# Where the clamp for the growth is made: a rectifier on the clamped sum in PSUM in place of a clamp of the unclamped sum in SBUF

### What is the reference?

```python
A_bar = jnp.exp(d_c[..., None] * A)                       # A = -exp(A_log)
BX = d_c[..., None] * B_c[:, :, None, :] * x_c[..., None]
log_A_cum = jnp.cumsum(jnp.log(jnp.maximum(A_bar, EPS)), axis=1)
A_cum = jnp.exp(jnp.minimum(log_A_cum, LOG_CLAMP))
A_cum_sh = jnp.concatenate([jnp.ones_like(A_cum[:, :1]), A_cum[:, :-1]], axis=1)
wcum = jnp.cumsum(BX / jnp.maximum(A_cum_sh, EPS), axis=1)
h_chunk = A_cum * wcum / jnp.maximum(A_bar, EPS) + h[:, None] * A_cum
y_c = jnp.einsum('bls,blds->bld', C_c, h_chunk) + D_param * x_c
```

### Which lines change?

For each slot ScalarE makes `room = relu(23.03 - a * cum)` from `cum` in PSUM, before the decay, and the growth is `exp(23.03 - room)`. The product of the triangle with delta, its two evacuations into `total`, and GpSimd's clamps of it are taken out, with the waits for them.

```diff
-ROOM_POOL = (0, 1, 2, 3, 4, 5, 6, 7, 8, 9, 10, 11, 12, 13, 14, 15)
...
-            def limit_sum(t, s):
-
-                if s == ROOM_POOL[0]:
-                    pool.wait_ge(front_act, at(FRONT_ACT, t, "total1"))
-                user, old = before(t, s, 1)
-                if user is not None:
-                    pool.wait_ge(growth_ready, slot_at(user, old))
-                stand(pool)
-                nc.gpsimd.tensor_scalar(room[:, :], total[:, :], limit[:, s:s + 1], 0.0,
-                                        ALU.min, ALU.max).then_inc(limited, 1)
...
             def rooms(t, s):
 
-                if s == min(x for x in range(NS) if x not in ROOM_POOL):
-                    act.wait_ge(front_act, at(FRONT_ACT, t, "total1"))
+                act.wait_ge(cum_ready, slot_at(t, s))
                 user, old = before(t, s, 1)
                 if user is not None:
                     act.wait_ge(growth_ready, slot_at(user, old))
-                nc.scalar.activation(room[:, :], total[:, :], ACT.Relu, bias=ln_top, scale=neg_a[:, s:s + 1]).then_inc(room_ready, 1)
+                nc.scalar.activation(room[:, :], cum[s % 2][:, :], ACT.Relu, bias=ln_top, scale=neg_a[:, s:s + 1]).then_inc(room_ready, 1)
 
             def growths(t, s):
 
                 act.wait_ge(decay_ready, slot_at(t, s))
-                if s in ROOM_POOL:
-                    act.wait_ge(limited, room_at(t, s))
-                    nc.scalar.activation(cum[s % 2][:, :], room[:, :], ACT.Exp, scale=pos_a[:, s:s + 1]).then_inc(growth_ready, 1)
-                else:
-                    act.wait_ge(room_ready, room_at(t, s))
-                    nc.scalar.activation(cum[s % 2][:, :], room[:, :], ACT.Exp, bias=ln_top, scale=-1.0).then_inc(growth_ready, 1)
+                act.wait_ge(room_ready, slot_at(t, s))
+                nc.scalar.activation(cum[s % 2][:, :], room[:, :], ACT.Exp, bias=ln_top, scale=-1.0).then_inc(growth_ready, 1)
...
-                        if slot not in ROOM_POOL:
-                            rooms(ahead, slot)
+                        rooms(ahead, slot)
                         decays(ahead, slot)
...
             def norm_xnT(t):
-                prev = t.shift(-1)
+                ended = t.shift(-3)
                 pe.wait_ge(norm_dve, at(NORM_DVE, t, "xn"))
-                if prev is not None:
-                    pe.wait_ge(front_act, at(FRONT_ACT, prev, "total1"))
+                if ended is not None:
+                    pe.wait_ge(end_dve, at(END_DVE, ended, "x2"))
...
-            def front_total(t, h):
-
-                earlier = t.shift(-2)
-                pe.wait_ge(front_dve, at(FRONT_DVE, t, "delta"))
-                if h == 0:
-                    front_free(t, "total0")
-                elif earlier is not None:
-                    pe.wait_ge(end_dve, at(END_DVE, earlier, "x2"))
-                nc.tensor.matmul((fbank, ebank)[h][:, :], tri_before[:, :], delta[t.parity][:, h * HALF:(h + 1) * HALF],
-                                 start=True, stop=True).then_inc(front_pe, 1)
...
-                        if s == 13:
-                            front_total(nxt, 0)
-                            front_total(nxt, 1)
```

More of the change, by code:

```diff
@@ L53 @@
 FRONT_ACT = ("xi0", "xi1", "xiT0", "tap3a", "xiT1", "tap3b", "z0", "xcT", "proj", "xc0", "abs", "exp", "over", "xc1",
-             "square", "ln", "z1", "total0", "total1", "ct")
-FRONT_PE = ("xi0", "xi1", "xiT0", "xiT1", "z0", "proj", "xc0", "xc1", "z1", "total0", "total1", "ct")
+             "square", "ln", "z1", "ct")
+FRONT_PE = ("xi0", "xi1", "xiT0", "xiT1", "z0", "proj", "xc0", "xc1", "z1", "ct")
 FRONT_POOL = ("skip",)
@@ L95, in slot_at @@
     return tile.n * NS + slot + 1
-def room_at(tile, slot):
-    same = [s for s in range(NS) if (s in ROOM_POOL) == (slot in ROOM_POOL)]
-    return tile.n * len(same) + same.index(slot) + 1
 def ring_at(tile, slot):
@@ L171, in mamba_block @@
         dx = [sb(f"dx{i}", [P, DI]) for i in range(2)]
-        total = sb("total", [P, DI])
         ygT = sb("ygT", [P, KI, P])
@@ L247, in mamba_block @@
         room_ready = sem("room_ready")
-        limited = sem("limited")
         cum_ready = sem("cum_ready")
@@ L526, in start @@
                     limit_step(t, s)
-                for s in range(2):
-                    if s in ROOM_POOL:
-                        limit_sum(t, s)
             def turn(t, s, more, more2):
@@ L556, in body @@
                     turn(t, s, more, more2)
[L557 to L560, removed]
                     if s + 3 < NS:
@@ L700, in front_ct @@
                 evacuate(t, "ct", ct[t.parity][:, :, :], fbank[0:NS, 0:2 * P].rearrange("s (a t) -> s a t", a=2))
-            def front_total(t, h):
-                prev = t.shift(-1)
-                if prev is not None:
-                    act.wait_ge(growth_ready, slot_at(prev, NS - 1))
-                evacuate(t, f"total{h}", total[:, h * HALF:(h + 1) * HALF], (fbank, ebank)[h][:, :])
             def decay_once(t):
@@ L789, in start @@
                 front_gate(t, 1)
-                front_total(t, 0)
-                front_total(t, 1)
                 front_ct(t)
@@ L796, in start @@
                 for s in range(2):
-                    if s not in ROOM_POOL:
-                        rooms(t, s)
+                    rooms(t, s)
                     decays(t, s)
@@ L1010, in end_attn, with end_qT @@
                     last.then_inc(end_pe, 1)
-            def end_qT(t, turned_in=None, summed_in=None):
+            def end_qT(t, turned_in=None):
                 if turned_in is not None:
                     pe.wait_ge(norm_act, at(NORM_ACT, turned_in, "xnT"))
-                if summed_in is not None:
-                    pe.wait_ge(front_act, at(FRONT_ACT, summed_in, "total1"))
                 pe.wait_ge(end_act, at(END_ACT, t, "q"))
@@ L1113, in body @@
                         if s == 0:
-                            end_qT(prev2, nxt if more else None, t)
+                            end_qT(prev2, nxt if more else None)
                         if s == 1:
@@ L1279, in front_delta @@
                     dve.wait_ge(step_ready, slot_at(earlier, NS - 1))
-                    dve.wait_ge(front_pe, at(FRONT_PE, earlier, "total1"))
                     dve.wait_ge(carry_logs, carry_at(earlier))
```

### What did one profiled run look like?

One profiled execution on the slowest core, in us unless ns is written; L12 is line 12 of the kernel. 1 busy time (PEld: TensorE's weight loads), 2 busy tenths in 40 slices (PEclk: granted clock), 3 DMA queues, 4 the chain that ended last, 5 costly groups with the idle time before them and its releaser, 6 DMA issues. The chain is left out here.

```text
span 5836.6 us, 78230 instructions
## 1 busy us (share of the span) xinstructions
PE 5616.2 (96%) x16088; PEld 2643.7 (45%) x16152; DVE 5351.4 (92%) x7057; ACT 3734.7 (64%) x4618; POOL 2457.2 (42%) x2139
## 2 busy tenths in 40 slices
PE   5999999999999999999999999999999999999998
PEld 2444444444444444444444444444444444444443
DVE  4999999999999999999999999999999999999997
ACT  3666666666666666666666666666666666666664
POOL 2444444444444444444444444444444444444443
PEclk9999999999999999999999999999999999999999
DMA  1122121121121211212212112112122121121220
GB/s 68 12 18 20 15 18 16 15 20 16 15 19 14 18 17 15 20 16 15 20 14 17 17 17 18 16 15 20 14 17 19 14 18 16 15 20 16 15 18 12
DMA packets 157893, 104.23 MB, mean 18 GB/s; under 512 B 121008, under 2 KB 121008, under 8 KB 157488
## 3 DMA queue, kind: packets, MB, share of 16 engines
q1 hardware_dynamic: 157488, 100.71, 19.0%
HBM read 42.63 MB, written 16.78 MB: 10 GB/s over the span
## 5 line engine op out<-in xcount | busy, mean ns | idle before, releaser
L487 POOL TENSOR_SCALAR room<-total,limit 128x1024 f32<-128x1024 f32 x1024 | 1183.1, 1155 | 3245.6 <-PE cum L1038 475.3
L739 ACT ACTIVATE decay<-cum,neg_a 128x1024 f32<-128x1024 f32 x1024 | 1137.3, 1111 | 1543.0 <-PE cum L1038 1539.3
L1048 PE MATMUL state<-sources,tri_upto 128*128 128x512 f32 x4096 | 1971.5, 604 | 123.9 <-DVE term L1380 123.5
L1038 PE MATMUL cum<-step,tri_before 128*128 128x512 f32 x4096 | 1938.8, 596 | 3.5 <-DVE sources L1367 3.5
L1380 DVE SCALAR_TENSOR_TENSOR term<-state,crow,decay 128x1024 f32<-128x1024 f32 x1024 | 1312.6, 1282 | 312.9 <-PE state L1048 196.0
L1390 DVE TENSOR_TENSOR acc<-acc,term 128x1024 f32<-128x1024 f32 x1024 | 1359.2, 1327 | 0.2
L1367 DVE SCALAR_TENSOR_TENSOR sources<-cum,brow,dx 128x1024 f32<-128x1024 f32 x1024 | 1305.5, 1275 | 10.0 <-ACT cum L755 10.0
L1038 PEld LDWEIGHTS cum<-step,tri_before 128*128 128x128 f32 x4096 | 781.1, 192 | 966.3 <-issue 943.7
L755 ACT ACTIVATE cum<-room,pos_a 128x1024 f32<-128x1024 f32 x1024 | 1143.6, 1117 | 110.6 <-POOL room L487 101.8
L1048 PEld LDWEIGHTS state<-sources,tri_upto 128*128 128x128 f32 x4096 | 743.3, 190 | 994.3 <-issue 867.3
L476 POOL TENSOR_SCALAR step<-delta,limit 128x1024 f32<-128x1024 f32 x1024 | 1144.7, 1118 | 8.3 <-PE cum L1038 7.0
(11 more groups left out here) (127 smaller groups left out, 3630.5 us busy)
## 6 DMA issues: line engine op xcount, KB each, us to landing
hfirst<-hrows SPq DMA_DIRECT2D x496, 64.0 KB, 3.9
xt<-in_x SPq DMA_DIRECT2D x64, 256.0 KB, 2.6
hrows<-term SPq DMA_DIRECT2D x1024, 4.0 KB, 1.6
xres<-in_x SPq DMA_DIRECT2D x64, 256.0 KB, 2.7
out_x<-xres SPq DMA_DIRECT2D x64, 256.0 KB, 2.1
gate_last<-gate SPq DMA_DIRECT2D x512, 0.5 KB, 2.0
win<-in_w_in SPq DMA_DIRECT2D x2, 2048.0 KB, 10.8
hrows<-hrows SPq DMA_DIRECT2D x64, 64.0 KB, 2.3
```

Of the source, the lines that this page charges most:

```text
L487: nc.gpsimd.tensor_scalar(room[:, :], total[:, :], limit[:, s:s + 1], 0.0, ALU.min, ALU.max).then_inc(limited, 1)
L739: nc.scalar.activation(decay[s % 4][:, :], cum[s % 2][:, :], ACT.Exp, scale=neg_a[:, s:s + 1]).then_inc(decay_ready, 1)
L1038: last = nc.tensor.matmul(cum[s % 2][:, cols], tri_before[:, :], step[s % 2][:, cols], start=True, stop=True)
L1048: last = nc.tensor.matmul(state[:, cols], tri_upto[:, :], source[s % 2][:, cols], start=True, stop=True)
```

### How long did it take before?

| what | value |
|---|---|
| median time | 5842.17 us |
| span of the profiled execution | 5836.6 us |
| TensorE busy | 5616.2 us, 96% |
| VectorE busy | 5351.4 us, 92% |
| ScalarE busy | 3734.7 us, 64% |
| GpSimd busy | 2457.2 us, 42% |
| ScalarE waits for `cum` ahead of the decay | 1539.3 us in 707 waits |
| VectorE waits for `state` ahead of `term` | 196.0 us in 345 waits |
| TensorE waits for `term` ahead of `state` | 123.5 us in 162 waits |
| weight loads for `cum` wait for `step`, from 300 to 5500 us | 13.8 us in 58 waits |

### What was predicted before the run?

The prediction took TensorE to bound most of a tile and VectorE to take over near its end. It summed 5842 + 80 - 77 - 14 = 5831 us, in effect a draw, range 5765 to 5900 us.

### Faster or slower?

The edit cost 0.59% of the run time.

| | us |
|---|---|
| before | 5842.20, 4 runs, 5839.98 to 5845.01 |
| after | 5879.36, 4 runs, 5867.68 to 5882.21 |
| ratio | 1.0059, 95% interval 1.0045 to 1.0074 |

The change made the kernel 37 us slower. The profiled execution has a span of 5877.6 us. First its page: part 1 (busy us, share of the span, instructions), and from part 5 the groups that answer to the earlier trace rows.

The account below looks back on a forecast made before the run.

Parts of the forecast that it names:

- ScalarE's loss, 80 us: Behind slot 7's two table loads, the added rectifier delays the evacuation of `proj`, for which TensorE waits: 64 x 1.25 us lost.
- strongest way to a slower kernel: ScalarE also falls behind in softplus slots 9 to 11, delaying `ln` and `xc1` by 1 us per tile: about 5895 us.
- The gain at the tile's end, 77 us: VectorE's addition, clear of GpSimd's multiply, shortens by 1.3 us; some 1.2 us reach the end, times 64 tiles.
- The product over delta, counted as nothing: Removing its four TensorE passes, about 1.7 us per tile, gains almost nothing: the next `state` product waits for `term` anyway.
- TensorE's waits for `step`, 14 us: TensorE's small waits for `step` give another 14 us of gain.

### Why was the prediction wrong?

The forecast was 5831 us, a draw made of 80 us lost, 77 us and 14 us gained; 5879.36 us was measured, 37 us more than the 5842.20 us of before. The main cause of the slowdown is ScalarE's rectifier, and it acts in one place: it delays a small evacuation (`proj`) around the two table loads of slot 7, for which TensorE waits. Leaving the rectifier out brought the kernel to 5789.95 us, 89.4 us less; the slots from VectorE's `term` 7 to 9 gave 88 us of that, from 10.95 to 9.57 us per tile, and the slots around them did not change. Moving only that evacuation ahead of the rectifier brought 5812.75 us, 66.6 us less than the changed kernel and below the kernel before; 43 us of it lie in these slots, the rest at the tiles' ends.

That loss had been foreseen. What made the forecast miss is the gain that was set against it, at the tiles' ends: 22 us in place of 77 us. A tile's end is here the stretch from `term` 13 to `term` 1 of the next tile. The loop's body holds two tiles: the even one ends inside the body, the odd one at the loop's edge. Times per tile are means of tiles 8 to 59. Point by point:

- **ScalarE's loss, 80 us: the place and the mechanism were right.** The prediction said that the rectifier fits into ScalarE's waits everywhere but behind the table loads, where TensorE would get `proj` 1.25 us later. These slots grew by 1.06 us per tile, 68 us; that is 88 us for the rectifier less 20 us from GpSimd's clamp, for which ScalarE no longer waits. The slots from 9 to 13, where the prediction saw its strongest way to a slower kernel (ScalarE late in the softplus), took 23.61 us before and after. The rectifier was costed as a decay, 1.11 us; its own record is 1.20 us, but the next operation starts 1.10 us after it. The Trainium skill, "ScalarE: Activation LUTs", section "What ACT_TABLE_LOAD costs", says that each pointer operand of one value per partition adds about 93 ns and that operations back to back overlap by about as much; the rectifier has one such operand more than the decay, 1204 against 1106 ns, and the trace agrees in both.
- **The gain at the tile's end, 77 us, is the step that failed.** The prediction said that VectorE's addition would shrink by 1.3 us when GpSimd's multiply moves away, and that "some 1.2 us reach the end" in each of 64 tiles. The addition did shrink, from 2.56 to 1.24 us. Yet the tiles' ends gained only 22 us (34 us lost in even tiles, 56 us won in odd ones). In odd tiles, at the loop's edge, it held: 22.53 us in place of 23.87 us where the clock stayed full, 1.3 us. In even tiles only 0.29 us came through (20.56 in place of 20.85 us), because TensorE binds there. These are its `state` products of slots 14, 15 and 0 in an even tile of the kernel before; only the first has waited:

```profile
1961.98 1.96 PE L1048 MATMUL state<-sources,tri_upto 128*128 128x512 f32 x4 [0.48 <-DVE term L1380]
...
1967.68 1.96 PE L1048 MATMUL state<-sources,tri_upto 128*128 128x512 f32 x4
...
1973.32 1.94 PE L1048 MATMUL state<-sources,tri_upto 128*128 128x512 f32 x4
```

That wait lies ahead of the slow addition, so a shorter addition doesn't touch it. From there to the `state` product of slot 1 TensorE stands idle for 0.06 us in even tiles and 2.58 us in odd ones. VectorE, for its part, stands still for 3.2 us ahead of `term` 15 in odd tiles, at the loop's edge, and for 0.01 us in even ones. The prediction had read the reach from the wait at the loop's edge and applied it to both kinds of tile.

- **The product over delta, counted as nothing, was not nothing.** The prediction said rightly that TensorE had to wait there in any case. But without those 1.7 us of work its idle time ahead of the `state` product of slot 14 grew from 0.48 to 2.01 us, and in 24 of 32 even tiles TensorE's granted clock then fell to half (1.2 in place of 2.4 GHz) for about 3.4 us, 1.68 us lost each, 40 us. This is the larger part of what the even ends fell short. With the product back as dead work there was no such stretch in any even tile, the even ends took 20.55 us, and the kernel took 5864.67 us, 14.7 us less for 110 us more of TensorE work; the odd ends took back half of what the even ones gained.
- **TensorE's waits for `step`, 14 us.** They are gone. Of the slots from 1 to 7, 8 us came back.

Together: 68 - 8 + 34 - 56 = 38 us in the stretches, 37 us measured. Against the forecast, the ends gave 55 us less and `step` 6 us less, and ScalarE cost 12 us less: 49 us, where the forecast was 48 us off. What stays open is why a given idle time of 2.01 us is followed by half clock in one tile and not in the next: in the kernel with the evacuation moved it was so in 7 of 32 even tiles in place of 24, at a spacing of the tiles that is 1% shorter. No run tests it, and some 24 us of what that kernel gained were luck.

### What carries over to other kernels?

Work that fits into an engine's waits on average is paid where that engine runs back to back: look for the table loads, and for the small evacuation behind them that another engine waits for, and move that one ahead. When work is taken from the engine that binds, look at what its idle time becomes just there; freed time ahead of a wait can cost clock. Follow a gain up to the end separately for each kind of tile, for the end inside the loop's body and the one at its edge can be bound by different engines.

### What did the hardware show that I had not expected?

- With TensorE 94 to 96% busy over the span, idle times of TensorE of 1.4 to 2.5 us were followed by half clock in some tiles: 2.4 us at the loop's edge before, 2.01 us after, 1.4 to 1.9 us with the product put back.
- TensorE's half clock goes with a collision of two other engines. VectorE's single-input subtraction and scaling of 512 columns, 0.54 us, takes 1.26 to 1.35 us where GpSimd's clamp of `step` is still running, and ends 0.28 us behind it. This is so in 20 of the 24 even tiles with half clock and in no other tile. With the evacuation moved it is so 10 times and without the rectifier 24 times, again only in tiles with half clock; before, and with the product put back, never. The clamp, which overlaps VectorE's addition too, takes 1.9 to 2.2 us there in place of 1.11 us. One such case, from the timelines of VectorE and of GpSimd:

```profile
2162.45 1.22 DVE L1324 TENSOR_TENSOR acc<-acc,term 128x1024 f32<-128x1024 f32 x1
2163.58 1.26 DVE L1280 TENSOR_SCALAR xn<-x,emv,esmall 128x512 f32<-128x512 f32 x1
```

```profile
2162.38 2.18 POOL L465 TENSOR_SCALAR step<-delta,limit 128x1024 f32<-128x1024 f32 x1 [4.92 <-ACT xcT L677]
```
